# One-by-one convolutions of a Fourier mixture layer as four 64x64 matmuls, on units of two tiles

## The chip, the cores and the metric

The kernel runs on one core of a Trainium2 chip. The metric is the device time of one execution, in microseconds (us). The engines run side by side and are ordered by semaphores: TensorE (PE, matmuls into PSUM; PEld is its weight load), VectorE (DVE), ScalarE (ACT, activations), GpSimd (POOL) and SyncE (SP), which here only issues DMAs.

## What is computed

The input is x, 8 images of 64 channels by 192 x 192, float32. Two layers follow each other; the change is in the first.

```python
# layer 0
h = group_norm(x);  h = afno(h)              # Fourier mixing of 32x32 modes
h = h + x;          residual = h
h = group_norm(h)
feats  = gelu(conv1x1(h, fe_w, fe_b))        # 64 -> 64 channels
shared = sum over s<2  of gelu(conv1x1(feats, shared_w[s], shared_b[s])) / 2
gf = feats.mean over the image               # gate network: three small layers,
...                                          # scores of 16 experts, softmax of the best 4
gate_w[b, e]                                 # 4 of 16 are not zero in an image
out = shared + sum over e of gelu(conv1x1(feats, expert_w[e], expert_b[e])) * gate_w[:, e]
x = out + residual
# layer 1: a Mamba block over all pixels as one sequence, 16 states
```

## The kernel before

Both layers are in one program, the first in `layer0`. The images are taken one by one. An image's upper half lies on partitions 0 to 63 (the channels) and its lower half on 64 to 127, so a tile is 128 x 18432 float32; `big` holds it. Each one-by-one convolution is a 128 x 128 matmul with the 64 x 64 weight twice on the diagonal and zeros beside it. 18432 columns are 36 tiles of `PIX` = 512.

An image passes these stages:

1. `transform`, first loop (L368): eight chunks of 32 small matmuls, from x by rows (`xh`, loaded apart by `load_rows`), each chunk copied out in halves by ScalarE (L518) and VectorE (L629). Beside the copies VectorE takes the statistics of x (`statistics`, L615), 48 pieces: 18 of them during the image before, 8 in chunks 0 and 1, and the rest from chunk 2 on, ahead of which VectorE waits for all loads of x (`x_loaded[1]`). The aggregation is L643.
2. The Fourier stages, the sum into `big` (L678), squares for the second norm (L546).
3. Features (L449, L552): 36 matmuls into four PSUM banks in turn; ScalarE's gelu writes `feats` in the arena and adds up `fsum`.
4. `convolve`: 216 uses, each one tile with one weight. Uses 0 to 71 are the two shared convolutions, 72 to 215 the four chosen experts. One use is a matmul (L488) into one of seven PSUM banks (`PR`), a gelu into one of six buffers (L575, `GR`) and a multiply-add on VectorE (L774) into `big` (shared) or `acc` (experts).

The gate network is cut into small steps that are put between the uses by fixed lists: `PE_GATE_AT`, `ACT_GATE_AT` and `DVE_GATE_AT` say after which use an engine does its next step. Each engine works its instructions in order, so a step that waits holds all behind it. Two steps on ScalarE leave gelu's table (a sigmoid and an exponential). The last steps on VectorE are `choose`, which writes gate, pick and the bias, and `expert` four times (L749 to L751), which makes the weight of each chosen expert: a product of all 16 weights with a one-hot row, and a sum over 16 for each half of the partitions. Only after the fourth (`conv_done`) do the expert uses begin.

SP issues, in this order: for each pair of tiles, when its last expert is added, two stores of `acc` to the scratch in DRAM; after every second pair one `load_x` of the next image (2048 columns, two DMAs) into the part of `big` that is done; after pairs 10, 13 and 16 a `load_rows` into freed parts of the arena. With `X_FIRST` = 5, the first five loads are counted in `x_loaded[0]`, on which the 18 early statistics wait, and four in `x_loaded[1]`. At the end of an image VectorE waits for all stores (`u_stored`). The images run in a loop on each engine; TensorE's loop holds `convolve(b)` and `transform(b + 1)`, and VectorE and TensorE have their last image written out after the loop.

In the second layer the core works through 288 blocks of 1024 columns. It uses quarters already: four 64 x 64 matmuls, one for each quarter of the array, that read the two halves of the partitions and write to the two halves (`state_sum`, L1081).

## Time and profile before

| | |
|---|---|
| median of 3 runs | 18156.73 us (18137.17 to 18160.33) |
| profiled execution | 18163.81 us |
| its span, first to last instruction | 18161.9 us |
| TensorE busy, mean granted clock | 88%, 0.949 |
| VectorE / ScalarE / GpSimd busy | 92% / 65% / 81% |
| moved by DMA | 3743.66 MB, mean 206 GB/s |

The busy shares are means over both layers; the first layer ends at about 3314 us, and GpSimd has nothing to do in it. The granted clock is a share of 2.4 GHz: 1.0 is that level and 0.5 is 1.2 GHz. A float32 matmul has two records in the trace. A line with xN in a timeline holds N instructions in a row; its second number is the time from the first start to the last end.

### The profile page before, as it was taken

How to read it: one execution, taken by the hardware profiler on the slowest of the kernel's cores; microseconds unless marked ns; L12 is line 12 of the kernel's file. 1: busy time of each engine (PE TensorE's matmuls, PEld its weight loads, DVE VectorE, ACT ScalarE, POOL GpSimd, SP SyncE). 2: the span in 40 equal slices, each digit the busy share in tenths (PEclk: the TensorE clock that was granted, in tenths of full speed). 3: DMA queues.
4: the chain of work that ended last, by engine and by line, in shares of the span. 5: the costliest groups of instructions: out<-in, count | busy, mean ns of one | idle time of the engine just before them, and what ended most of it. 6: DMA issues, size and time to landing. Idle time of an engine off the chain costs nothing. (4 is left out here: it accounts for less than half of the span.)

```text
span 18161.9 us, 268863 instructions
## 1 busy us (share of the span) xinstructions
PE 16058.0 (88%) x73036; PEld 5952.3 (33%) x73036; DVE 16660.0 (92%) x11809; ACT 11770.7 (65%) x13477; POOL 14751.8 (81%) x6628
## 2 busy tenths in 40 slices
PE   8999999888888888888888888888888888888888
PEld 5666665222222222222222222222222222222222
DVE  5655666899999999999999999999999999999999
ACT  4655566666666666666666666666666666666666
POOL 0000000599999999999999999999999999999999
PEclk9888889999999999999999999999999999999999
DMA  3332222477777777777777777777777777777776
GB/s 79 81 75 66 63 63 61 159 240 238 238 238 237 236 238 241 237 237 237 238 236 238 240 239 237 238 238 237 237 239 240 237 238 238 238 237 237 241 237 218
DMA packets 1188464, 3743.66 MB, mean 206 GB/s; under 512 B 156768, under 2 KB 257232, under 8 KB 1178960
## 3 DMA queue, kind: packets, MB, share of 16 engines
q1 hardware_dynamic: 1188176, 3740.25, 64.2%
q8 instruction: 129, 2.11, 0.0%
q14 instruction: 159, 1.30, 0.0%
HBM read 3550.89 MB, written 188.74 MB: 206 GB/s over the span
## 5 line engine op out<-in xcount | busy, mean ns | idle before, releaser
L1366 POOL TENSOR_TENSOR m_hc<-m_h,m_hc 128x1024 f32<-128x1024 f32 x4608 | 10882.6, 2438 | 7.7 <-DVE m_h L1346 7.7
L1346 DVE TENSOR_TENSOR_SCAN m_h<-m_decay,m_h,m_slots 128x1024 f32<-128x1024 f32 x3168 | 7270.6, 2334 | 0.1
L1375 POOL TENSOR_TENSOR m_bsb<-m_du,m_bsb 128x1024 f32<-128x1024 f32 x1440 | 3550.6, 2466 | 3381.7 <-DVE m_du L1357 3381.0
L1081 PE MATMUL m_y_ps<-m_hc,m_ident 64*64 64x512 f32 x36864 | 4650.3, 619 | 98.8 <-POOL m_hc L1366 90.4
L1283 ACT ACTIVATE m_decay<-m_delta,m_a_neg 128x1024 f32<-128x1024 f32 x3168 | 3501.2, 1141 | 596.7 <-DVE m_h L1346 560.8
L1330 DVE TENSOR_TENSOR m_slots<-m_du,m_slots 128x1024 f32<-128x1024 f32 x3168 | 3751.0, 1218 | 116.5 <-PE m_slots L1073 113.2
L1073 PE MATMUL m_slots<-m_parts,m_sel 96*128 96x512 bf16 x6336 | 2057.2, 409 | 1568.1 <-DVE m_h L1346 1503.9
L1346 DVE TENSOR_TENSOR_SCAN m_h<-m_slots,m_h,m_bsb 128x1024 f32<-128x1024 f32 x1440 | 3351.5, 2327 | 0.4 <-ACT m_slots L1278 0.4
L1278 ACT ACTIVATE m_slots<-m_delta,m_a_neg 128x1024 f32<-128x1024 f32 x1440 | 1607.7, 1116 | 2550.0 <-DVE m_h L1346 2550.0
L1081 PEld LDWEIGHTS m_y_ps<-m_hc,m_ident 64*64 64x64 f32 x36864 | 1195.9, 134 | 2699.5 <-issue 2699.1
L1073 PEld LDWEIGHTS m_slots<-m_parts,m_sel 96*128 96x128 bf16 x6336 | 389.4, 98 | 4231.8 <-DVE m_h L1346 3601.9
L488 PE MATMUL f_ps<-f_arena,f_conv_w 128*128 128x512 f32 x3456 | 1533.3, 603 | 60.5 <-ACT f_g L575 21.5
L575 ACT ACTIVATE f_g<-f_ps,f_conv_b 128x512 f32<-128x512 f32 x1152 | 777.6, 688 | 273.6 <-PE f_ps L488 171.5
L488 PEld LDWEIGHTS f_ps<-f_arena,f_conv_w 128*128 128x128 f32 x3456 | 657.8, 193 | 891.0 <-issue 770.6
L1224 ACT ACTIVATE m_delta<-m_proj 128x1024 f32<-128x1024 f32 x288 | 294.7, 1023 | 820.3 <-PE m_proj L1126 820.3
L1183 ACT ACT_TABLE_LOAD x581 | 745.4, 1283 | 14.9 <-DVE m_w_skip L1322 4.6
L1122 PE MATMUL m_proj<-m_e_plus,m_ident 128*128 128x512 f32 x1152 | 738.5, 729 | 7.0 <-ACT m_e_plus L1220 7.0
L1100 PE MATMUL m_proj<-m_u,m_w_convA 128*128 128x512 f32 x1152 | 648.4, 645 | 89.0 <-DVE m_du L1357 68.6
L1203 ACT ACTIVATE m_e_abs<-m_proj,m_dt_b 128x1024 f32<-128x1024 f32 x288 | 320.7, 1114 | 528.4 <-PE m_proj L1116 528.4
L1123 PE MATMUL m_proj<-m_e_abs,m_ident 128*128 128x512 f32 x1152 | 623.3, 623 | 0.0
L1116 PE MATMUL m_proj<-m_xc,m_w_dt 128*128 128x512 f32 x1152 | 599.8, 602 | 0.0
L1125 PE MATMUL m_proj<-m_du,m_ident 128*128 128x512 f32 x1152 | 591.9, 595 | 0.0
(233 smaller groups left out, 18220.3 us busy)
## 6 DMA issues: line engine op xcount, KB each, us to landing
m_hc<-c_scratch SPq DMA_DIRECT2D x4608, 512.0 KB, 6.0
m_bsb<-b_scratch SPq DMA_DIRECT2D x1440, 512.0 KB, 5.1
m_u<-u_scratch SPq DMA_DIRECT2D x288, 256.8 KB, 4.0
m_u<-u_scratch SPq DMA_DIRECT2D x288, 256.5 KB, 3.6
f_big<-in_x_dram SPq DMA_DIRECT2D x144, 512.0 KB, 6.9
u_scratch<-f_acc SPq DMA_DIRECT2D x288, 256.0 KB, 3.2
m_ures<-u_scratch SPq DMA_DIRECT2D x576, 128.0 KB, 4.6
out_dram<-m_ost SPq DMA_DIRECT2D x576, 128.0 KB, 2.3
```

The source lines that it names most:

```text
L488: pe.matmul(ps[use % PR][:, :], conv_w[:, e, :], feats[:, i * PIX:(i + 1) * PIX], start=True, stop=True).then_inc(cv_ready, 1)
L575: act.activation(g_buf[use % GR], ps[use % PR][:, :], ACT.Gelu, bias=conv_b[:, e:e + 1]).then_inc(g_done, 1)
L1073: mm = pe.matmul(slots[:, n % 2, j * TOK:(j + 1) * TOK], sel[:, j * NS + n, :], parts[q][:, :], start=True, stop=True)
L1081: mm = pe.matmul(y_ps[j * C:(j + 1) * C, r, :], ident[r * C:(r + 1) * C, r * C:(r + 1) * C], hc[r * C:(r + 1) * C, n % RING, j * TOK:(j + ...
L1122: pe.matmul(proj[:, j, :], ident[:, :], e_plus[:, j, :], start=True, stop=False)
L1183: act.preload_act_table_set(name)
L1278: act.activation(slots[:, n % 2, :], delta[q][:, :, :].rearrange("p j t -> p (j t)"), ACT.Exp, scale=a_neg[:, n:n + 1]).then_inc(expy_done, 1)
L1283: act.activation(decay[:, n % A_RING, :], delta[q][:, :, :].rearrange("p j t -> p (j t)"), ACT.Exp, scale=a_neg[:, n:n + 1]).then_inc(exp_ ...
L1330: dve.tensor_tensor(slots[:, n % 2, :], du[q][:, :, :].rearrange("p j t -> p (j t)"), slots[:, n % 2, :], ALU.mult).then_inc(dbu_done, 1)
L1346: dve.tensor_tensor_scan(h[:, n, :], a, b, h[:, n, MAC - 1:MAC], ALU.mult, ALU.add).then_inc(scan_done, 1)
L1366: pool.tensor_tensor(hc[:, n % RING, :], h[:, n, :], hc[:, n % RING, :], ALU.mult).then_inc(hc_done, 1)
L1375: pool.tensor_tensor(b, du[q][:, :, :].rearrange("p j t -> p (j t)"), b, ALU.mult).then_inc(dbuy_done, 1)
```

## The change

Features and convolutions work on pairs of tiles (1024 columns, `PAIRS` = 18), and each matmul becomes four quarters: weight rows of one half of the partitions, 512 columns, into one half of one PSUM bank. `hh` and `t` are chosen so that the two halves of an output unit lie in two neighbouring banks. The gelu and the multiply-add then work on 1024 columns at once. So 36 feature units become 18, and 216 uses 108: 36 shared, 72 of experts. The order of the uses is by rounds of three pairs: for each round and each weight three pairs in turn. There are three slots of two PSUM banks and three gelu buffers of 1024 columns, all three outside the arena. The sums of the experts go into `big` in place, and the stores read `big`; `acc` is gone. So the loads of the next image's x wait for the stores of the round before, and the last two for the stores of the last round; VectorE no longer waits for them. `X_FIRST` becomes 4 and the early statistics follow uses 84 to 101, one each. The expert weights are made on GpSimd, with a product and four halvings by addition, and each has its own count of `conv_done`, so that the first use of expert k waits for expert k alone.

```diff
-SHARED_USES = N_PIX * SHARED
-USES = SHARED_USES + N_PIX * TOP_K
+USE = [(3 * g + k, e) for stage in (range(SHARED), range(SHARED, CONVS))
+       for g in range(PAIRS // 3) for e in stage for k in range(3)]
+SHARED_USES = PAIRS * SHARED
+USES = len(USE)
+SLOTS = 3
+ROUND = 3
-PE_GATE_AT = (3, 8, 13, 21, 28, 38, 44, 44)
-ACT_GATE_AT = (4, 9, 14, 22, 30)
+PE_GATE_AT = (1, 4, 7, 11, 15, 21, 25, 25)
+ACT_GATE_AT = (2, 5, 8, 12, 18)
+DVE_GATE_AT = {"attend": 9, "spread": 13, "rank": 16, "weigh": 19, "normalise": 23, "pick": 27}
-X_FIRST = 5
+X_FIRST = 4
-STAT_AT = USES - 3 * STAT_EARLY
+STAT_AT = 84
+        QUARTERS = ((0, 0), (1, 1), (1, 0), (0, 1))
...
# SP, in image()
+                loaded = 0
+                for g in range(PAIRS // ROUND):
+                    for k in range(ROUND):
+                        p = g * ROUND + k
+                        wait_summed(sp, b, max(u for u in range(USES) if USE[u][0] == p))
+                        for hh in range(2):
+                            sp.dma_start(u_dram[...], big[...]).then_inc(u_stored[g % 2], 16)
+                        if not last and p in rows_free:
+                            load_rows(b + 1, rows_free[p])
+                    if not last and g > 0:
+                        sp.wait_ge(u_stored[(g - 1) % 2], ...)
+                        while (loaded + 1) * XLOAD <= g * ROUND * 2 * PIX:
+                            load_x(b + 1, loaded)
+                            loaded += 1
+                if not last:
+                    sp.wait_ge(u_stored[1], b * (PAIRS * 16) + PAIRS * 16)
+                    while loaded < N_XLOAD:
+                        load_x(b + 1, loaded)
+                        loaded += 1
...
# TensorE, features; the convolutions alike, with conv_w[rows, e, rows] and feats
-                    pe.matmul(ps[4 + i % 4][:, :], fe_s[:, :], big[:, i * PIX:(i + 1) * PIX], start=True, stop=True).then_inc(fe_ready, 1)
+                for p in range(PAIRS):
+                    if p >= 2:
+                        pe.wait_ge(fe_done, b * PAIRS + p - 1)
+                    pe.sem_inc(quarters_begun, 1)
+                    for t, hh in QUARTERS:
+                        half = slice(hh * IMG_C, (hh + 1) * IMG_C)
+                        mm = pe.matmul(ps[4 + 2 * (p % 2) + hh][t * IMG_C:(t + 1) * IMG_C, :], fe_s[half, half],
+                                       big[half, (2 * p + t) * PIX:(2 * p + t + 1) * PIX], start=True, stop=True)
+                    mm.then_inc(fe_ready, 1)
+                    if e >= SHARED and (use < SHARED_USES + (CONVS - SHARED) * ROUND) and USE[use - 1][1] != e:
+                        pe.wait_ge(conv_done, b * TOP_K + (e - SHARED + 1))
...
# VectorE
+                    h = big[:, 2 * p * PIX:2 * (p + 1) * PIX]
+                    dve.scalar_tensor_tensor(h, g_buf[use % 3][:, :],
+                                             1 / SHARED if e < SHARED else gate[:, e - SHARED:e - SHARED + 1],
+                                             h, ALU.mult, ALU.add).then_inc(acc_done, 1)
+                    if not last and use >= STAT_AT:
+                        if done == 0:
+                            dve.wait_ge(x_loaded[0], b * (32 * X_LOADS[0]) + 64 * X_LOADS[0])
-                for i in range(2):
-                    dve.wait_ge(u_stored[i], b * (16 * PAIRS) + 16 * PAIRS)
...
# GpSimd, expert(k), after pick_done
+                    step(pool.tensor_tensor(prod, exp_w[:, :, :], pick[:, k, :].unsqueeze(2).to_broadcast([128, EXPERTS, IMG_C]), ALU.mult))
+                    for n in (8, 4, 2):
+                        step(pool.tensor_tensor(prod[:, 0:n, :], prod[:, 0:n, :], prod[:, n:2 * n, :], ALU.add))
+                    pool.tensor_tensor(conv_w[lo, SHARED + k, lo], prod[lo, 0, :], prod[lo, 1, :], ALU.add)
+                    ins = pool.tensor_tensor(conv_w[hi, SHARED + k, hi], prod[hi, 0, :], prod[hi, 1, :], ALU.add)
+                    ins.then_inc(conv_done, 1)
```

## Rows read from the trace of the kernel before

**Rows 1.** Busy time by stage: features, shared, experts, transform; last image and transition; layer two.

```profile
core 0: us, PE busy (x) PEld busy (x) DVE busy (x) ACT busy (x) POOL busy (x), PEclk, DMA share, GB/s
669.40:703.30 33.90, 33.05 (x72) 14.22 (x72) 0.16 (x2) 29.29 (x73) 0.00 (x0) 0.94 0.00 1
703.30:785.60 82.30, 76.03 (x176) 32.69 (x177) 69.38 (x109) 55.41 (x86) 0.00 (x0) 0.96 0.07 15
785.60:905.90 120.30, 120.30 (x312) 55.01 (x311) 110.77 (x163) 95.51 (x140) 0.00 (x0) 1.00 0.69 170
905.90:980.70 74.80, 68.76 (x485) 68.46 (x483) 21.18 (x38) 10.70 (x10) 0.00 (x0) 0.59 0.43 92
...
3113.30:3313.60 200.30, 191.64 (x448) 83.65 (x448) 175.40 (x252) 150.90 (x225) 0.00 (x0) 0.99 0.18 45
2944.20:2987.40 43.20, 41.97 (x487) 41.72 (x486) 21.43 (x40) 10.98 (x10) 0.00 (x0) 1.00 0.61 132
3400.00:18100.00 14700.00, 12909.83 (x60250) 3917.11 (x60248) 14564.11 (x8324) 9767.53 (x10329) 14696.03 (x6598) 0.97 0.73 238
```

**Rows 2.** Timeline of TensorE: start, length, line, shapes, count.

```profile
782.55 20.76 PE L488 MATMUL f_ps<-f_arena,f_conv_w 128*128 128x512 f32 x48
...
10018.62 2.81 PE L1081 MATMUL m_y_ps<-m_hc,m_ident 64*64 64x512 f32 x24
```

**Rows 3.** ScalarE: timeline of the squares, then groups by line (total, mean ns).

```profile
638.99 0.92 ACT L546 ACTIVATE f_acc<-f_big,f_gm 128x768 f32<-128x768 f32 x1
...
639.90 0.92 ACT L546 ACTIVATE f_acc<-f_big,f_gm 128x768 f32<-128x768 f32 x1
...
L1203 ACT ACTIVATE m_e_abs<-m_proj,m_dt_b 128x1024 f32<-128x1024 f32 x288 | 320.7, 1114 | 528.4 <-PE m_proj L1116 528.4
L575 ACT ACTIVATE f_g<-f_ps,f_conv_b 128x512 f32<-128x512 f32 x1152 | 777.6, 688 | 273.6 <-PE f_ps L488 171.5
L575 ACT ACT_TABLE_LOAD x16 | 20.5, 1283 | 0.3
```

**Rows 4.** Timeline of VectorE: multiply-adds, the ends of `rank`, statistics; a product's group.

```profile
723.99 2.49 DVE L774 SCALAR_TENSOR_TENSOR f_big<-f_g,f_big 128x512 f32<-128x512 f32 x4
...
731.57 0.15 DVE L713 TENSOR_TENSOR f_sc<-f_ps,f_g_b 16x16 f32<-16x16 f32 x1
...
733.84 0.69 DVE L774 SCALAR_TENSOR_TENSOR f_big<-f_arena,f_big 128x512 f32<-128x512 f32 x1 [0.19 <-DVE f_col L723]
...
785.57 1.41 DVE L774 SCALAR_TENSOR_TENSOR f_acc<-f_g,f_gate,f_big 128x512 f32<-128x512 f32 x2
...
801.49 0.75 DVE L774 SCALAR_TENSOR_TENSOR f_acc<-f_g,f_gate,f_big 128x512 f32<-128x512 f32 x1
...
921.10 1.90 DVE L615 BATCH_NORM_STATS2 f_st<-f_big 128x6 f32<-128x384 f32 x4
...
L1330 DVE TENSOR_TENSOR m_slots<-m_du,m_slots 128x1024 f32<-128x1024 f32 x3168 | 3751.0, 1218 | 116.5 <-PE m_slots L1073 113.2
```

**Rows 5.** VectorE's reductions for the expert weights, one of two equal lines.

```profile
L750 DVE TENSOR_REDUCE f_conv_w<-f_xh 64x64 f32<-64x1024 f32 x32 | 60.6, 1895 | 1.1
```

**Rows 6.** GpSimd's products in the second layer, groups by line.

```profile
L1366 POOL TENSOR_TENSOR m_hc<-m_h,m_hc 128x1024 f32<-128x1024 f32 x4608 | 10882.6, 2438 | 7.7 <-DVE m_h L1346 7.7
...
L1380 POOL TENSOR_TENSOR m_pc<-m_pc,m_sq 128x512 f32<-128x512 f32 x288 | 388.3, 1348 | 12.3 <-ACT m_sq L1266 12.3
```

**Rows 7.** Stretches of 3 us after an image's sums, as in rows 1.

```profile
906.00:909.00 3.00, 3.00 (x38) 3.00 (x37) 0.00 (x0) 0.00 (x0) 0.00 (x0) 1.00 1.10 261
...
921.00:924.00 3.00, 2.70 (x17) 2.71 (x18) 3.00 (x7) 0.00 (x0) 0.00 (x0) 0.50 1.12 206
```

**Rows 8.** Timelines of VectorE and TensorE at a transition, and at the last.

```profile
920.23 1.01 DVE L629 COPY f_arena<-f_ps 96x512 f32<-96x512 f32 x1 [14.39 <-issue]
...
921.30 25.86 PE L368 MATMUL f_ps<-f_dft_h,f_arena 96*96 96x64 f32 x160 [4.85 <-DVE f_arena L629]
...
2950.25 1.21 DVE L629 COPY f_arena<-f_ps 96x512 f32<-96x512 f32 x1 [6.03 <-DMA u_scratch<-f_acc]
...
2951.69 16.53 PE L368 MATMUL f_ps<-f_dft_h,f_arena 96*96 96x64 f32 x192
```

More of the change, by code:

```diff
@@ L209, in layer0 @@
         prod_b = sb("prod_b", [128, TOP_K, EXPERTS])
[L211 to L214 removed]
+        g_buf = [sb(f"g{i}", [128, 2 * PIX]) for i in range(3)]
         s_dc = sb("s_dc", [IMG_C, MODES])
@@ L757, in image @@
-                gate_step = {"attend": attend, "spread": spread, "rank": rank, "weigh": weigh, "normalise": normalise, "pick": choose,
-                             "expert0": lambda: expert(0), "expert1": lambda: expert(1), "expert2": lambda: expert(2),
-                             "expert3": lambda: expert(3)}
-                for use in range(USES):
-                    p, e, t = at_use(use)
-                    i = 2 * p + t
-                    if use == SHARED_USES:
-                        dve.wait_ge(conv_done, b + 1)
-                        assert own[0] == STEPS, own[0]
-                    dve.wait_ge(g_done, b * USES + use + 1)
-                    if use >= 2:
-                        dve.wait_ge(acc_done, b * USES + use - 1)
-                    if e == SHARED and t == 0 and p >= 2:
-                        dve.wait_ge(u_stored[p % 2], b * (16 * PAIRS) + 32 * (p // 2))
-                    h = big[:, i * PIX:(i + 1) * PIX]
-                    total = acc[p % 2][:, t, :]
-                    dve.scalar_tensor_tensor(h if e < SHARED else total, g_buf[use % GR], 1 / SHARED if e < SHARED else gate[:, e - SHARED:e - SHARED + 1],
-                                             h if e <= SHARED else total, ALU.mult, ALU.add).then_inc(acc_done, 1)
@@ new lines, in choose @@
+                    dve.tensor_reduce(conv_b[:, SHARED:CONVS], prod_b[:, :, :], AX.X, ALU.add).then_inc(pick_done, 1)
+                gate_step = {"attend": attend, "spread": spread, "rank": rank, "weigh": weigh, "normalise": normalise, "pick": choose}
+                done = 0
+                for use, (p, e) in enumerate(USE):
+                    dve.wait_ge(g_done, b * USES + use + 1)
+                    before = [u for u in range(use) if USE[u][0] == p]
+                    if before:
+                        wait_summed(dve, b, before[-1])
+                    h = big[:, 2 * p * PIX:2 * (p + 1) * PIX]
+                    dve.scalar_tensor_tensor(h, g_buf[use % 3][:, :],
+                                             1 / SHARED if e < SHARED else gate[:, e - SHARED:e - SHARED + 1],
+                                             h, ALU.mult, ALU.add).then_inc(acc_done, 1)
@@ L778, in image @@
                             gate_step[name]()
-                    if not last and use >= STAT_AT and (use - STAT_AT) % 3 == 0:
-                        if use == STAT_AT:
+                            assert name != "pick" or own[0] == STEPS, own[0]
+                    if not last and use >= STAT_AT:
+                        if done == 0:
                             dve.wait_ge(x_loaded[0], b * (32 * X_LOADS[0]) + 64 * X_LOADS[0])
-                        statistics((use - STAT_AT) // 3)
-                for i in range(2):
-                    dve.wait_ge(u_stored[i], b * (16 * PAIRS) + 16 * PAIRS)
+                        if done < STAT_EARLY:
+                            statistics(done)
+                            done += 1
+                assert last or done == STAT_EARLY, done
             dve.wait_ge(x_loaded[0], 32 * X_LOADS[0])
@@ L792, in _, with image, step, expert @@
             image(B - 1, True)
+        @block.gpsimd
+        def _(pool):
+            lo, hi = slice(0, 64), slice(64, 128)
+            def image(b):
+                own = [0]
+                def step(ins):
+                    own[0] += 1
+                    ins.then_inc(exp_step, 1)
+                    pool.wait_ge(exp_step, b * (4 * TOP_K) + own[0])
+                def expert(k):
+                    if k == 0:
+                        pool.wait_ge(pick_done, b + 1)
+                    step(pool.tensor_tensor(prod, exp_w[:, :, :], pick[:, k, :].unsqueeze(2).to_broadcast([128, EXPERTS, IMG_C]), ALU.mult))
[4 more added lines that the diff above has]
+                    ins.then_inc(conv_done, 1)
+                    pool.wait_ge(conv_done, b * TOP_K + (k + 1))
+                for k in range(TOP_K):
+                    expert(k)
+            with pool.Fori(0, B) as b:
+                image(b)
 def layer1(nc, semaphores, d, u_dram, out, tokens, image_tokens):
```

111 lines of the change are left out of this document (47 added, 64 removed).

## The prediction

> **What bounds the kernel now.** I read the time by stage first, because a mean over the span mixes limits. The first layer ends at 3313.6 us of the 18161.9 and has eight images of some 410 us; the second is not touched. In the stage rows of one image [rows 1] the reader is to see which engine has no gap. In the features (33.9 us) and in the expert convolutions (120.3 us) TensorE is busy to the end and at its higher clock. The shared convolutions (82.3 us) hold some 20 us that are neither (72 matmuls at the cost below are 62): there VectorE builds the expert weights. The next image's first transform (74.8 us) runs at a mean granted clock of 0.59, and the same stage before the last image, at 1.00, takes 43.2.
>
> Next, what one matmul costs. 48 records of L488 are 24 matmuls of 128x512 and take 20.76 us, 0.865 each [rows 2]. In the second layer three groups of four 64x64 quarters (24 records of L1081) take 2.81, 0.94 a group with the tail of the last one, which weighs eight times less in the row of 24. So four quarters of 512 columns cost about what one full matmul costs, 0.86 or a little more. A pair of tiles, 1.73 us now, then takes that once, and TensorE stops being the bound.
>
> **Features.** ScalarE is next. The trace has no gelu with an accumulator over 1024 columns; its nearest row is the 768-column square, with its accumulator read, at 0.91 us start to start [rows 3]. A 1024-column activation takes 1.114 us, so 256 columns more at (1.114 - 0.688) / 512 = 0.83 ns are 0.21, and a unit costs 1.13. 18 units are 20.3. The stage's start, with a table load and first matmuls below full clock (its mean is 0.94), is today 33.9 - 36 x 0.865 = 2.8; first units twice as long add some 0.6: 23.7. **Gain 33.9 - 23.7 = 10.2, times 8 = 82.**
>
> **Shared convolutions.** ScalarE's unit, without the read, is 1.114 at most. VectorE's multiply-add with a constant runs four in 2.49 us at 0.69 each, 0.60 start to start, 0.09 less than its length [rows 4]; no row has it over 1024 columns, but the product of that size takes 1.218, so less 0.09 it costs 1.13, and VectorE is the bound. 36 units are 40.8. Its 23 small gate steps stay: the eleven of `rank` take 733.84 - 731.57 = 2.27 with their waits, so 23 are 4.7. ScalarE leaves gelu's table twice, for two loads of 1.283 [rows 3] and a small activation, 2.8 us each time; the three buffers between it and VectorE hold a lead of one or two units, so I take 2 of each as seen, 4 in all. The order is now by units, and the other gate steps find two or three units (2 to 3 us) between producer and consumer, as many microseconds as before; I put 0.4 on them. Start-up is a matmul, a gelu and the semaphores around them, 0.86 + 1.11 and about 0.9 (an estimate). Sum 52.8. **Gain 82.3 - 52.8 = 29.5, times 8 = 236.** Half of it are the reductions alone that VectorE no longer does for the expert weights, 8 x 1.895 = 15.2 [rows 5].
>
> **Expert weights on GpSimd.** A product of 1024 columns takes 2.44 and one of 512 takes 1.35 [rows 6], so about 2.1 ns a column and 0.26 fixed: 2.44 + 1.35 + 0.8 + 0.5 + 2 x 0.4 and the semaphores are some 6 us an expert, ready 6, 12, 18 and 24 after `pick`. `pick` comes after use 27. Use 36 is due 8 x 1.13 = 9.1 later on VectorE and its matmul 2.2 before that (0.86, 1.11 and the semaphores); each next expert's first use is three units, 3.6 us, further: 6.9, 10.5, 14.1, 17.7. The last is 6 us late, and TensorE, behind it ScalarE and VectorE, waits for it: **cost 6**. Whether the two engines slow each other is not shown: beside GpSimd in the second layer VectorE always has one operand in PSUM, here `big` and `g_buf` are both in SBUF. Bounds: none, and all of GpSimd's 4 x 6 = 24 us with VectorE still. I take no more than the 6, since those GpSimd rows come from a stretch with VectorE busy 99% of the time [rows 1].
>
> **Expert convolutions.** 24 multiply-adds with a gate scalar start within 801.49 - 785.57 = 15.92 us while VectorE drains its lead, 0.663 each [rows 4]; 512 columns more add 1.13 - 0.60 = 0.53, so a unit costs 1.197, and 72 units 86.2. 18 statistics at 1.90 / 4 = 0.475 are 8.6. Then a new wait. `STAT_AT` is 84, and there VectorE waits for loads 0 to 3 of the next image. Load 3 is issued on SP in round 3 after the last store of that round, which is released by use 83. Ahead of it in the same queue are three stores (1.57 MB) and a row load (1.18 MB), with its own 1.05 it is 3.8 MB. The queues moved 206 to 261 GB/s when full [rows 7]; I take 225, nearer to the lower one, in which row loads weigh more. That is 16.9 us from use 81, plus 1.9 left of the round before (3.67 MB, 16.3 us, in a round of 14.4), less the 3.6 that VectorE still works: **a wait of 15.2 us**. Behind it on VectorE stand use 85 and all after it, so ScalarE stops three units later and TensorE too. Bounds: 1 us, if load 3 is served beside the older transfers, to 18 at 206 GB/s. Sum 86.2 + 8.6 + 6 + 15.2 = 116.0, **gain 4.3 in seven images**; the last has no statistics and no wait: its stages take 200.3 now, so 118.0 after the shared 82.3, and 86.2 + 6 = 92.2 then, **gain 25.8**.
>
> **The next transform.** Today VectorE returns at 920.23, 14.39 us after its last sum [rows 8]; where the loop is left it waited 6.03 for the stores, so 8.3 are the loop's own. TensorE stood 4.85 us for it in the third chunk, its granted clock fell from 1.00 to 0.50 (1.2 GHz), and a chunk then cost 25.86 / 2.5 = 10.3 instead of 16.53 / 3 = 5.5. So at six of seven transitions (idle 4.6 to 5.3); the seventh had no idle and kept the clock. The change drops the wait for the stores: VectorE returns 8.3 after the sums, chunk 2 begins at +9.3, chunk 4 ends at +25.8. But `x_loaded[1]` now counts five loads, and 7 and 8 go out only after the last stores. Left at the end are three stores, rows 4 and three loads, 5.9 MB from 2.4 before the end: 26.2 us, plus 4.3 left of round 4 (4.85 MB in a round of 17.3), so the loads land at +28.1. Four statistics (1.9) and the copy of chunk 3 (1.0) follow at +31, and row load 5, queued behind the loads, lands at +33.3. TensorE stands 7.5 us: longer than the 4.85 after which the clock was at the lower level. The last three chunks take 30.9, and a copy and five statistics (3.4) lead to the aggregation at +67.6. **Gain 7.2 at six transitions, loss 24.4 at the seventh: 19.** If the clock stays, the three chunks take 16.5 and the aggregation is at +53.2.
>
> **Sum.** 82 + 236 + 7 x 4.3 + 25.8 + 19 = 393; less 2 because three last stores, not one, are awaited before the second layer loads: 391. The profiled execution took 18163.8 (span 18161.9 and 1.9 around it), 7 over the median of the runs: 18163.8 - 391 = 17773, on the median 17766. I say **17765**, 2.2% less. Its own range, 17690 to 17840, takes in the bounds of the gate stalls and of the queue's rate.
>
> **Rivals.**
>
> *The wait of 15.2 is not there, or the clock stays up in the transform.* The first is worth 7 x 14.2 = 99, the second 7 x 14.4 = 101: **17665**. For the second: in the seventh transition TensorE held the clock through the same matmuls. Against both: one queue, and an idle time longer than those that lowered it. Chance 0.18.
>
> *GpSimd is kept out while VectorE runs.* Then no expert is ready before VectorE stops for it, four times: 24 us of standstill in place of 6, 18 x 8 = 144, **17910**. For it: VectorE works without a gap there, and the second layer's rows have other operands. Chance 0.17. The Trainium skill, SBUF — State Buffer, "Who interferes with whom", has a VectorE instruction with two SBUF inputs contend with a GpSimd instruction that reads SBUF; by that rule this is the case, or half of it, and no run here shows it yet.
>
> *The lower clock begins earlier.* After the 15.2 us standstill TensorE gets half work (0.86 in a unit of 1.67). If it enters the transform at the lower clock, eight chunks of 10.3 from 4.9 before the end put the aggregation at +81: 13.4 more at seven transitions, **17860**. Chance 0.12.
>
> *Slower: the quarters do not hold the clock in the convolutions.* At the lower level a unit costs 1.72, more than VectorE's 1.13 or 1.20, and TensorE is the bound again: features 18 x 1.72 + 3.4 = 34.4 against 33.9, shared 62 + 8 = 70 against 82.3, experts 124 + 11 for the two waits against 120.3, and the transform at +81 against +74.8. That is +9 an image; the last transition, +81 against 43.2, adds 32: 18161 + 100 = **18260**. It decides when more than some 70% of an image's 126 units run low: the units are 18 + 36 + 72, and 8 x 126 x 0.55 = 554 is lost if all do, 391 gained if none. For it: TensorE will be idle 25 to 30% of a unit; against it: 0.97 over the second layer, which is full of quarters and gaps [rows 1]. Chance 0.07.
>
> **How the numbers follow.** Forecast 0.46. 0.46 + 0.18 + 0.17 + 0.12 + 0.07 = 1. The range reaches to the fast rival's lower half and over the GpSimd rival: 17620 to 17930. 0.2%, 36 us, is about what a measurement of this kernel tells from no change. Faster has the forecast and the first three rivals, 0.93, less 0.02 for several of them at once: 0.91. Slower is 0.06 of the last rival, and the rest, 0.03, is the same.
>
> **What will show it.** Features 23 to 24 us with ScalarE busy and 18 gelus; shared stage about 53; VectorE idle some 15 us after use 84, released by the load of `big`; GpSimd's products near 2.4 us, or far longer if the two engines collide; TensorE idle 5 to 9 us before chunk 5 and then 10.3 a chunk; group of four quarters 0.86 start to start in L488's place. Wrong it would be if that is 1.7 or more at the higher clock, if the queue does not serve in order, or if 1024-column instructions cost twice the 512-column ones with no fixed part saved.

## The result, and the profile after

The changed kernel takes **17951.1 us** (median of 4 runs, 17942.2 to 17961.9), the kernel before it 18155.2 (4 runs). The ratio is 0.989, with a 95% interval of 0.9872 to 0.9907. The forecast was 17765, with a range to 17930: the kernel is faster, but by 204 us instead of 390, and outside the range.

The profiled execution of the changed kernel has a span of 17940.1 us, 221.8 less than before (the medians are 204 apart). By stage, over all eight images, in us, from the stage starts in the two timelines:

| stage | gain forecast | gain measured |
|---|---|---|
| features | 82 | 72 |
| sums (shared and experts), seven images | 237 | 120 |
| sums, last image | 55 | 37 |
| transform to the aggregation, seven transitions | 19 | -32 |
| aggregation to features | 0 | 19 |
| start, and handover to the second layer | -2 | 6 |

First the stage rows of one image after, as in [rows 1]. The stretches are: features; shared up to `pick`; from `pick` until GpSimd is through; experts up to the wait; the wait; statistics; the first and the later part of the transform.

```profile
core 0: us, PE busy (x) PEld busy (x) DVE busy (x) ACT busy (x) POOL busy (x), PEclk, DMA share, GB/s
621.97:646.78 24.81, 20.73 (x144) 4.55 (x144) 0.16 (x2) 22.10 (x37) 0.00 (x0) 0.93 0.01 2
646.78:694.90 48.12, 36.75 (x276) 12.16 (x280) 36.72 (x53) 37.86 (x40) 0.00 (x0) 0.89 0.01 1
694.90:734.80 39.90, 21.55 (x120) 5.80 (x124) 29.74 (x18) 17.27 (x16) 34.66 (x24) 0.70 0.05 12
734.80:797.40 62.60, 46.91 (x356) 10.79 (x348) 47.98 (x40) 46.28 (x42) 0.00 (x0) 0.93 0.75 199
797.40:812.00 14.60, 9.70 (x56) 2.35 (x56) 14.53 (x18) 8.83 (x8) 0.00 (x0) 0.70 0.01 2
812.00:833.40 21.40, 15.77 (x135) 7.23 (x136) 21.40 (x24) 13.46 (x13) 0.00 (x0) 1.00 0.92 228
833.40:844.70 11.30, 10.17 (x78) 10.04 (x77) 1.41 (x4) 3.35 (x3) 0.00 (x0) 0.66 1.01 274
844.70:909.40 64.70, 63.51 (x394) 63.35 (x394) 20.09 (x36) 7.52 (x7) 0.00 (x0) 0.50 0.55 118
```

Two rows stand out. In the third VectorE does 18 instructions in 39.90 us beside a busy GpSimd. In the last the granted clock is 0.50 throughout, while in [rows 1] the whole transform had a mean of 0.59 and the last one 1.00.

VectorE's timeline shows two of its waits between the gate steps ahead of `pick`, then the multiply-adds of the third stretch, and the wait for x load 3 (the bracket is the idle time before the row and who ended it).

```profile
664.63 1.22 DVE L781 SCALAR_TENSOR_TENSOR f_big<-f_g,f_big 128x1024 f32<-128x1024 f32 x1 [2.21 <-ACT f_g L601]
...
669.29 1.23 DVE L781 SCALAR_TENSOR_TENSOR f_big<-f_g,f_big 128x1024 f32<-128x1024 f32 x1 [1.09 <-ACT f_g L601]
...
694.83 14.69 DVE L781 SCALAR_TENSOR_TENSOR f_big<-f_g,f_big 128x1024 f32<-128x1024 f32 x8
709.44 5.34 DVE L781 SCALAR_TENSOR_TENSOR f_big<-f_g,f_gate,f_big 128x1024 f32<-128x1024 f32 x3
718.75 3.18 DVE L781 SCALAR_TENSOR_TENSOR f_big<-f_g,f_gate,f_big 128x1024 f32<-128x1024 f32 x2 [3.97 <-ACT f_g L601]
...
734.77 1.28 DVE L781 SCALAR_TENSOR_TENSOR f_big<-f_g,f_gate,f_big 128x1024 f32<-128x1024 f32 x1 [4.50 <-ACT f_g L601]
...
797.47 0.56 DVE L641 BATCH_NORM_STATS2 f_st<-f_big 128x6 f32<-128x384 f32 x1 [14.54 <-DMA f_big<-in_x_dram]
```

Eight multiply-adds take 14.69 us, 1.83 each, where ahead of `pick` they are 1.13 to 1.17 apart. GpSimd's timeline of the same image shows the other side: the first and the last expert.

```profile
694.96 2.85 POOL L820 TENSOR_TENSOR f_xh<-f_exp_w,f_pick 128x1024 f32<-128x1024 f32 x1 [345.10 <-DVE f_conv_b L771]
697.89 5.18 POOL L822 TENSOR_TENSOR f_xh<-f_xh 128x512 f32<-128x512 f32 x3
703.15 1.18 POOL L823 TENSOR_TENSOR f_conv_w<-f_xh 64x64 f32<-64x64 f32 x1
704.38 1.21 POOL L824 TENSOR_TENSOR f_conv_w<-f_xh 64x64 f32<-64x64 f32 x1
...
731.03 0.32 POOL L824 TENSOR_TENSOR f_conv_w<-f_xh 64x64 f32<-64x64 f32 x1
```

An expert takes up to 10.6 us, and the four are ready 10.7, 20.4, 27.6 and 36.5 us after `pick`, not 6, 12, 18 and 24.

TensorE's timeline shows the transform, first at the second transition, then at the seventh. It answers to [rows 8].

```profile
828.69 5.91 PE L380 MATMUL f_ps<-f_dft_h,f_xh 96*96 96x64 f32 x67 [0.47 <-ACT f_g L601]
835.72 8.94 PE L380 MATMUL f_ps<-f_dft_h,f_xh 96*96 96x64 f32 x61 [1.13 <-issue]
...
2741.92 11.09 PE L380 MATMUL f_ps<-f_dft_h,f_xh 96*96 96x64 f32 x128 [0.47 <-ACT f_g L601]
...
2753.18 16.53 PE L380 MATMUL f_ps<-f_dft_h,f_arena 96*96 96x64 f32 x192 [0.17 <-ACT f_arena L542]
2778.25 20.74 PE L380 MATMUL f_ps<-f_dft_h,f_xh 96*96 96x64 f32 x128 [8.54 <-DMA f_xh<-in_x_dram]
```

At the second, 1.13 us pass in the middle of chunk 1 in which TensorE waits for nothing that the profile shows. The clock, 1.00 ahead of it, is 0.50 a few microseconds behind it, as the stretches of 2 us show, and every later chunk costs 10.24 us.

```profile
834.00:836.00 2.00, 0.87 (x11) 0.74 (x10) 0.00 (x0) 0.00 (x0) 0.00 (x0) 1.00 0.98 346
836.00:838.00 2.00, 2.00 (x21) 2.00 (x20) 1.40 (x2) 0.88 (x1) 0.00 (x0) 0.75 0.85 212
838.00:840.00 2.00, 2.00 (x15) 2.00 (x14) 0.00 (x0) 1.87 (x3) 0.00 (x0) 0.50 1.11 263
```

Six transitions have such a gap, 1.13 to 1.69 us. The seventh has none: there the clock holds until TensorE waits 8.54 for row load 5, and the aggregation is 65.9 us behind the last sum instead of 75 to 77.

### The profile page after: what moved, and what is told of

It reads as the page before. It is cut to its first block, busy times and chain, and to the rows that moved or that the text cites. A ratio compares the mean times of both kernels' runs of the same rounds, so it can differ in the third digit from the quotient of the medians.

```text
span 17940.1 us, 271689 instructions
## 1 busy us (share of the span) xinstructions
PE 15485.1 (86%) x77068; PEld 5511.1 (31%) x77068; DVE 16390.0 (91%) x10849; ACT 11499.8 (64%) x12325; POOL 15017.8 (84%) x6820
## 4 chain that ended last, share of the span: by engine, by line
POOL 41%; issue 20%; DMA 10%; DVE 4%; SPq 3%; PE 3%; ACT 1%; POOLq 1%; DVEq 0%; ACTq 0%
POOL m_hc L1406 27%; POOL m_bsb L1415 12%; DMA m_hc<-c_scratch 10%; DVE m_h L1386 4%; POOL m_ost L1425 1%; SPq L1087 1%; POOL m_pc L1420 1%; SPq L1048 1%; PE m_slots L1113 1%; SPq L1049 1%; PE m_y_ps L1121 1%; PE m_proj L1162 0%; SPq L1072 0%; PE m_proj L1163 0%; PE m_proj L1165 0%
## 5 line engine op out<-in xcount | busy, mean ns | idle before, releaser
L1415 POOL TENSOR_TENSOR m_bsb<-m_du,m_bsb 128x1024 f32<-128x1024 f32 x1440 | 3496.8, 2428 | 156.2 <-DVE m_du L1397 154.8
L820 POOL TENSOR_TENSOR f_xh<-f_exp_w,f_pick 128x1024 f32<-128x1024 f32 x32 | 77.9, 2434 | 2724.4 <-DVE f_conv_b L771 2722.6
L512 PE MATMUL f_ps<-f_arena,f_conv_w 64*64 64x512 f32 x6912 | 988.7, 677 | 353.0 <-ACT f_g L601 177.2
L601 ACT ACTIVATE f_g<-f_ps,f_conv_b 128x1024 f32<-128x1024 f32 x864 | 940.3, 1115 | 458.2 <-PE f_ps L512 233.9
L1264 ACT ACTIVATE m_delta<-m_proj 128x1024 f32<-128x1024 f32 x288 | 295.0, 1024 | 815.3 <-PE m_proj L1166 815.3
L781 DVE SCALAR_TENSOR_TENSOR f_big<-f_g,f_gate,f_big 128x1024 f32<-128x1024 f32 x576 | 729.0, 1321 | 87.6 <-ACT f_g L601 87.1
L1162 PE MATMUL m_proj<-m_e_plus,m_ident 128*128 128x512 f32 x1152 | 700.3, 694 | 7.0 <-ACT m_e_plus L1260 7.0
```

The costliest lines, as they stand in the source:

```text
L512: mm = pe.matmul(ps[2 * (use % SLOTS) + t][hh * IMG_C:(hh + 1) * IMG_C, :], conv_w[rows, e, rows], feats[rows, (2 * p + hh) * PIX:(2 * p + ...
L601: act.activation(g_buf[use % 3][:, :], v, ACT.Gelu, bias=conv_b[:, e:e + 1]).then_inc(g_done, 1)
L781: dve.scalar_tensor_tensor(h, g_buf[use % 3][:, :], 1 / SHARED if e < SHARED else gate[:, e - SHARED:e - SHARED + 1], h, ALU.mult, ALU.add ...
L1415: pool.tensor_tensor(b, du[q][:, :, :].rearrange("p j t -> p (j t)"), b, ALU.mult).then_inc(dbuy_done, 1)
```

## The experiments

Times are medians; the ratio is to the kernel before, run on the same chip, with its 95% interval. The kernel before took 18145 to 18163 us in these sessions, so rows that differ by less than some 20 us are not told apart. "T" is the end of an image's last sum, and "+75" is 75 us behind it.

| kernel | us | ratio |
|---|---|---|
| changed | 17951 | 0.989 (0.9872 to 0.9907) |
| three loads first | 17856 | 0.9834 (0.9818 to 0.9851) |
| no back jumps | 17968 | 0.9892 (0.9875 to 0.9908) |
| weights on VectorE | 17968 | 0.9892 (0.9876 to 0.9909) |
| GpSimd beside | 18077 | 0.9955 (0.9938 to 0.9972) |
| rows first | 17842 | 0.983 (0.9814 to 0.9847) |
| loads held | 17816 | 0.9821 (0.9804 to 0.9837) |
| weights by tree | 17894 | 0.9859 (0.9842 to 0.9875) |
| held, no back jumps | 17716 | 0.9755 (0.974 to 0.977) |
| the same, tree | 17651 | 0.9725 (0.9711 to 0.9738) |
| five loads early | 17608 | 0.9699 (0.9686 to 0.9712) |
| GpSimd long (one run) | 18594 | - |
| GpSimd in the transform (one run) | 17963 | - |

**1. Three loads first.** The wait at use 84.

```diff
-X_FIRST = 4
-STAT_EARLY = 18
+X_FIRST = 3
+STAT_EARLY = 16
```

> The changed kernel (17951 us) with two numbers altered: the early statistics need x loads 0 to 2 instead of 0 to 3, and there are 16 of them instead of 18; the other two are taken in the transform. Theory 1: VectorE's 14.54 us after use 84 are a wait for load 3 alone. Load 2 has landed by then, so the wait goes (under 1 us left), the last sum comes 14.5 us earlier in seven images, and as the queue stands still for some 14 us while VectorE waits, the later loads come earlier by the same time: 17951 - 7 x 14.5 = 17850. The transform still runs its chunks at 10.24 us, because the clock falls there after TensorE's gap in chunk 1, not for the standstill before. Theory 2: the queue is the limit, and the wait comes back in the transform as a wait for the later x loads and rows: 17930 to 17951. Theory 3: the standstill itself brings the lower clock; without it the chunks are 5.5 us and 13 to 24 us more are gained in each transform: 17690 to 17760.

Measured 17856, 95 us less. VectorE's timeline has no idle time at use 84 any more:

```profile
734.19 27.59 DVE L781 SCALAR_TENSOR_TENSOR f_big<-f_g,f_gate,f_big 128x1024 f32<-128x1024 f32 x23
761.69 0.56 DVE L641 BATCH_NORM_STATS2 f_st<-f_big 128x6 f32<-128x384 f32 x1
```

T comes some 14.5 us earlier. All seven transitions still have a gap (0.77 to 2.40 us) and an aggregation at +76 to +79. Theory 1 holds: the wait was real, and the lower clock does not come from it.

**2. No back jumps.** VectorE's and ScalarE's image loops written out.

```diff
-            with dve.Fori(0, B - 1) as b:
+            for b in range(B - 1):
...
-            with act.Fori(0, B) as b:
+            for b in range(B):
```

> The changed kernel with the image loops of VectorE and ScalarE written out, so that neither jumps back between two images; TensorE, SyncE and GpSimd keep their loops. Theory 1: in six of seven transitions VectorE returns 3.15 us after its last sum and TensorE has a gap of 1.1 to 1.7 us in chunk 1, and right behind it the granted clock is 0.50; in the seventh, where those loops are left, VectorE returns after 0.97, TensorE has no gap, and the clock is 1.00 for five chunks, with the aggregation 65.9 us after the last sum instead of 76. Then all seven go as the seventh: 6 x 10.1 = 61 us less, 17890. Theory 2: TensorE's gap is its own, or the clock falls because its work was half a unit before; then the chunks stay at 10.24 and only VectorE's 2.2 us may go, off the path: 17940 to 17951.

Measured 17968, not less than the changed kernel. VectorE returns after 0.97 us everywhere, as expected, but TensorE's gap stays in five of seven transitions. In TensorE's timeline a transition without it stands ahead of one with it:

```profile
457.51 11.33 PE L380 MATMUL f_ps<-f_dft_h,f_xh 96*96 96x64 f32 x128 [0.47 <-ACT f_g L601]
468.68 16.48 PE L380 MATMUL f_ps<-f_dft_h,f_arena 96*96 96x64 f32 x192
492.65 20.74 PE L380 MATMUL f_ps<-f_dft_h,f_xh 96*96 96x64 f32 x128 [7.49 <-DMA f_xh<-in_x_dram]
...
831.18 5.91 PE L380 MATMUL f_ps<-f_dft_h,f_xh 96*96 96x64 f32 x67 [0.48 <-ACT f_g L601]
838.21 8.89 PE L380 MATMUL f_ps<-f_dft_h,f_xh 96*96 96x64 f32 x61 [1.13 <-issue]
```

Without the gap the aggregation came at +64.7 and +66.9, with it at +75 to +77. So the gap is not VectorE's jump (theory 1 falls on its cause), and with the same half-busy units ahead the clock does hold where there is no gap (theory 2 falls on its second reason). What the two transitions give back is lost elsewhere: each features stage is some 0.9 us longer, and the stage between aggregation and features takes 101 us instead of 94 in three images instead of one.

**3. Weights on VectorE, and GpSimd beside them.** The first undoes the GpSimd part alone; the second adds GpSimd's 24 instructions again with nobody waiting for them.

```diff
+                    step(dve.tensor_tensor(prod, exp_w[:, :, :], pick[:, k, :]..., ALU.mult))
+                    dve.tensor_reduce(conv_w[lo, SHARED + k, lo], prod[lo, :, :]..., AX.X, ALU.add)
+                    ins = dve.tensor_reduce(conv_w[hi, SHARED + k, hi], prod[hi, :, :]..., AX.X, ALU.add)
...
+                pool.wait_ge(conv_done, b * TOP_K + TOP_K)
+                    step(pool.tensor_tensor(spare, exp_w[:, :, :], pick[:, k, :]..., ALU.mult))
```

> The changed kernel with the expert weights back on VectorE, each a product and two reductions (1.22 + 1.90 + 1.90 = 5.05 us), after uses 27, 29, 31 and 33; GpSimd does nothing in this layer. Theory 1, VectorE and GpSimd slow each other: VectorE's multiply-adds behind the gate are 1.13 to 1.20 us apart from the first one on, against 1.83 beside GpSimd now. From pick to the end of the disturbance the changed kernel takes 39.9 us for 19 units that would take 22.2, so 17.7 are lost in an image; here VectorE pays 4 x 5.05 = 20.2 instead, 2.5 more in each of eight images: 17970. Theory 2, GpSimd is only late and the multiply-adds are slow for something else (a 1024-column multiply-add with a gate scalar at that place): they stay near 1.8, and 19 units take 34 and the weights 20: 18070 or more.

> The kernel with the expert weights on VectorE, and beside it GpSimd does the same 24 instructions for an image once more, after the weights are ready, into a buffer that nobody reads: nobody waits for it. Theory 1, the two slow each other: beside them VectorE's multiply-adds are some 1.8 us apart instead of 1.2, GpSimd takes 30 to 36 us as in the changed kernel, and VectorE loses a third of that, 10 to 12 us in each of eight images: 80 to 96 us over the kernel with the weights on VectorE. Theory 2, only GpSimd's lateness costs: no more than 10 us over it.

Measured 17968 and 18077. The first is as theory 1 said (17970; so close is partly luck): 20 us an image of VectorE's own work cost as much as GpSimd's "free" work, and its multiply-adds are at most 1.20 apart from the first one on. The second is the price of contention without any lateness: 109 us, **13.6 an image**, more than the 80 to 96 expected. Its rows of VectorE and of GpSimd:

```profile
741.54 49.50 DVE L791 SCALAR_TENSOR_TENSOR f_big<-f_g,f_gate,f_big 128x1024 f32<-128x1024 f32 x32
```
```profile
746.20 2.77 POOL L827 TENSOR_TENSOR f_arena<-f_exp_w,f_pick 128x1024 f32<-128x1024 f32 x1
749.04 5.18 POOL L829 TENSOR_TENSOR f_arena<-f_arena 128x512 f32<-128x512 f32 x3
```

32 multiply-adds take 49.50 us; at 1.197 they would take 38.3.

**4. GpSimd long, and GpSimd in the transform.** Which work of VectorE collides. Both start from the weights on VectorE; GpSimd makes products of 1024 columns into a spare buffer, 56 from the weights on, or 24 from T on. The diff shows the products alone.

```diff
+                for k in range(N_IDLE):
+                    step(pool.tensor_tensor(spare, exp_w[:, :, :], pick[:, k % TOP_K, :]..., ALU.mult))
```

> The kernel with the expert weights on VectorE by reductions, and beside it GpSimd runs 56 products of 1024 columns for an image into a buffer that nobody reads, from the ready weights to some 20 to 40 us into the next transform. Theory 1: VectorE is slowed only where it has two inputs in SBUF: the multiply-adds with a gate scalar go from 1.20 to some 1.8 us, the statistics (one input in SBUF) stay at 0.47 and the copies of the transform (input in PSUM) at 1.03. Theory 2: GpSimd slows whatever VectorE does: statistics to 0.7 and copies to 1.5.

> The kernel with the expert weights on VectorE by reductions (17968), and GpSimd runs 24 products of 1024 columns from each last sum on, beside the next transform, into a buffer that nobody reads. There VectorE has copies with their input in PSUM (1.02 to 1.03 us alone) and statistics with one input in SBUF (0.475 start to start, 0.54 long alone); beside multiply-adds with two inputs in SBUF the same products took 2.69 and the multiply-adds 2.41 instead of 1.27. Theory 1: only two SBUF inputs collide: copies stay 1.03, statistics 0.475, GpSimd's product at 2.44 or less, time as without, 17968 within 20. Theory 2: any work of VectorE collides: copies and statistics go up by half or more beside GpSimd, and its products stay near 2.7.

In the long run the two alternate one to one. Timelines of VectorE and GpSimd:

```profile
816.11 136.43 DVE L791 SCALAR_TENSOR_TENSOR f_big<-f_g,f_gate,f_big 128x1024 f32<-128x1024 f32 x48
```
```profile
810.37 141.09 POOL L827 TENSOR_TENSOR f_arena<-f_exp_w,f_pick 128x1024 f32<-128x1024 f32 x50 [308.71 <-DVE f_conv_w L778]
```

A multiply-add every 2.84 us and a product every 2.82: more than the 1.8 expected. The products ended ahead of the statistics, so the second half of that expectation had to be seen in the transform. Groups of VectorE and GpSimd there (total, mean ns):

```profile
L642 DVE BATCH_NORM_STATS2 f_st<-f_big 128x6 f32<-128x384 f32 x29 | 13.9, 537 | 1.6 <-DMA f_big<-in_x_dram 1.6
L656 DVE COPY f_arena<-f_ps 96x512 f32<-96x512 f32 x8 | 8.2, 1029 | 54.8 <-PE f_ps L380 51.6 <-issue 3.2
```
```profile
L827 POOL TENSOR_TENSOR f_arena<-f_exp_w,f_pick 128x1024 f32<-128x1024 f32 x24 | 45.6, 1900 | 336.7 <-DVE f_big L791 334.9
```

Statistics (542 ns without GpSimd, mean of all) and copies (1019) are as before, and the product takes 1.90 us. So, among the forms tried here, the price is paid by the one with two inputs in SBUF. Alone the two cost 1.20 + 1.90 = 3.10, together 2.83: they hardly overlap. The Trainium skill, SBUF — State Buffer, "Who interferes with whom", says that a VectorE instruction with two SBUF inputs and a GpSimd instruction that reads SBUF contend, and that one with at most one SBUF input, outside VectorE's two-port modes, does not; these rows agree with both halves.

**5. Rows first, then loads held.** Row loads 5 to 7 ahead of the last x loads; then also x loads 4 to 8 held until chunk 2 of the next image is through. Both start from the three loads first. The diff leaves out the groups of the late statistics and SyncE's image loop, which is written out in both.

```diff
-                        while (loaded + 1) * XLOAD <= g * ROUND * 2 * PIX:
+                        while (loaded + 1) * XLOAD <= g * ROUND * 2 * PIX and loaded < 4:   # rows first: < 6
...
                 if not last:
+                    late_rows(b + 1)
                     sp.wait_ge(u_stored[1], b * (PAIRS * 16) + PAIRS * 16)
```

> The kernel with three loads first, and at the transition SyncE issues row loads 5, 6 and 7 ahead of x loads 6, 7 and 8 instead of behind them; VectorE takes its late statistics in four groups, each behind its own loads, so that no copy of a chunk waits for x load 8; SyncE's image loop is written out. Seen so far in 35 transitions of five kernels: where TensorE has a gap of 0.59 us or more in chunk 1 (32 - 5 cases) the chunks cost 10.24 and the aggregation is at +75 to +79 from the last sum; where it has none or 0.32, the clock stays up until TensorE waits 7.5 to 10 us for row load 5, and the aggregation is at +65 to +67. Theory 1: the gap decides, it is TensorE's code that comes late beside a full data queue, and the queue is as full as before: gap and half clock stay, and at that clock no row load was late, so 17856, within 20. Theory 2: the order of the loads is what limits the transform: the aggregation comes at +48 in all seven, 17856 - 7 x 28 = 17660.

> The kernel with the rows first, and x loads 4 to 8 held back until the next image's chunk 2 is through (behind row load 7), so that at the last sum the data queue holds only the last stores and row load 4. Theory 1: TensorE's gap in chunk 1 comes from the full data queue, beside which its code arrives late; here the queue is nearly empty there, the gap goes, the clock stays at 1.00, the chunks cost 5.5 us, the held loads land some 37 us after the last sum, and the aggregation is at +48 to +52 instead of +77: 17856 - 7 x 27 = 17670. Theory 2: the gap comes from the code itself (its place or length) or the clock falls for the half-busy units before: gap or half clock stay, aggregation at +77 to +80, 17850 to 17880.

The 35 transitions that the first expectation speaks of have 30 gaps of 0.59 us or more, not 27, and five without. Rows first: 17842, and seven gaps out of seven; the order of the loads limits nothing while the clock is low. Loads held: 17816, not 17670. Over the 12.8 us ahead of T the queues are busy 0.53 of the time instead of 1.05, TensorE's gap is gone in all seven, and VectorE returns after 0.97 to 1.02 us though its loop still jumps back.

The traces also name what TensorE waits for in its gap. Around T a packet of 16 KiB moves on an instruction queue (q8 in the DMA view; that it is TensorE's is read from the times below). Four transitions, in us from T:

| kernel, transition | packet lands | TensorE stands from | and goes on |
|---|---|---|---|
| changed, second | +0.82 | +1.19 | +2.31 |
| changed, seventh | -1.10 | no gap | |
| three loads first, second | +1.99 | +1.19 | +3.59 |
| loads held, second | -3.89 | no gap | |

Over the eleven timed kernels with quarters there are 77 transitions. In 46 TensorE stands in chunk 1, for 0.30 to 2.40 us; in all 46 that packet lands 0.00 to 1.99 behind T, and TensorE goes on 1.22 to 1.61 after it. In the other 31 it lands 0.35 or more ahead of T. Where the loads are held as here it starts 4.7 ahead of T, beside full queues from 2.4 ahead to 0.6 behind. So the gap is TensorE's code, late beside full data queues, as theory 1 had it.

But the clock falls all the same, 7 to 10 us behind T, and the aggregation stays at +75 to +77. Timelines of TensorE and ScalarE show why:

```profile
793.12 11.09 PE L387 MATMUL f_ps<-f_dft_h,f_xh 96*96 96x64 f32 x128
804.90 9.14 PE L387 MATMUL f_ps<-f_dft_h,f_arena 96*96 96x64 f32 x69 [0.69 <-ACT f_arena L549]
```
```profile
802.53 1.28 ACT L549 ACT_TABLE_LOAD   x1 [7.08 <-issue]
803.83 1.92 ACT L549 ACTIVATE f_arena<-f_ps 96x512 f32<-96x512 f32 x2
```

ScalarE returns late from its own jump, loads a table, and chunk 2 waits 0.60 to 0.89 us for its copy. Theory 1 was right on the gap and wrong that nothing else stood behind it.

**6. Held, no back jumps.** Experiments 2 and 5 together, each of which left the clock low.

> The kernel with the loads held (17816 us), and VectorE's and ScalarE's image loops written out. With the loads held TensorE's gap for its code and VectorE's late return are gone, yet the clock falls 8 to 15 us after the last sum: ScalarE returns 7.1 us after its last gelu (5.0 after the last sum) and loads a table for 1.28, and chunk 2 waits 0.60 to 0.89 us for its copy. In the kernel with the loops written out ScalarE had no table load there and returned at once. Theory 1 (any idle time of TensorE of some 0.6 us or more in the first chunks brings the lower clock): without that wait all seven transforms keep 1.00 to their end, as row load 5 is no longer late either; chunks of 5.5 us, held loads land some 37 us after the last sum, the aggregation at +47 to +52 instead of +76: 17816 - 7 x 27 = 17630. Theory 2 (the half-busy units before the transform bring the lower clock, and the gaps only go with it): the clock falls in most of the seven all the same: 17790 to 17816.

Measured 17716. (In the kernel with the loads held the clock falls 7 to 10 us behind T, not 8 to 15.) The granted clock is 1.00 over the chunks in seven of seven. Stretches ahead of and behind a T at 779.1:

```profile
700.00:779.00 79.00, 66.16 (x511) 18.31 (x503) 78.91 (x76) 64.68 (x59) 0.00 (x0) 1.00 0.66 180
779.00:790.00 11.00, 11.00 (x133) 11.00 (x131) 3.00 (x5) 3.13 (x3) 0.00 (x0) 1.00 0.97 277
790.00:800.00 10.00, 10.00 (x120) 10.00 (x119) 3.29 (x5) 1.94 (x2) 0.00 (x0) 1.00 1.11 247
800.00:810.00 10.00, 10.00 (x120) 10.00 (x120) 2.06 (x2) 1.22 (x3) 0.00 (x0) 1.00 1.08 247
```

The aggregation comes at +54 to +60, not at +47 to +52: the queues are full over the stretches shown (shares of 0.97 to 1.11), the held loads land late, and 16 statistics follow them. So of 186 us expected here 100 came; the written-out loops also cost about 0.9 us in each features stage, as in experiment 2.

**7. Weights by tree.** A product and a tree of additions on VectorE, first alone, then on the kernel of experiment 6.

```diff
+                    step(dve.tensor_tensor(prod, exp_w[:, :, :], pick[:, k, :]..., ALU.mult))
+                    for n in (8, 4, 2):
+                        step(dve.tensor_tensor(prod[:, 0:n, :], prod[:, 0:n, :], prod[:, n:2 * n, :], ALU.add))
```

> The kernel with the expert weights on VectorE, but in GpSimd's form: a product and a tree of additions (512, 256, 128 columns, then two of 64) instead of two reductions of 1.9 us. By its rows so far a 1024-column product takes 1.22 and a 512-column one about 0.69, so an expert costs some 1.22 + 0.69 + 0.4 + 0.3 + 0.4 = 3.0 us instead of 5.05. Theory 1 (what is lost in the changed kernel is the contention of VectorE and GpSimd): 4 x 2.05 x 8 = 66 less than with the reductions, 17968 - 66 = 17902, and 49 less than the changed kernel. Theory 2 (the stage is bound by TensorE's or ScalarE's restart behind the weights, not by VectorE's work): within 20 of 17968.

> The same kernel, with the expert weights on VectorE by product and tree, and nothing on GpSimd. Theory 1 (each cause has its own price): the tree takes 57 us off as it did from the changed kernel (17951 to 17894): 17630 - 57 = 17575 if the clock stays, 17760 if it doesn't. Theory 2 (the prices overlap: what VectorE gains behind the gate is lost again as a wait for the data queue, which has less time for the same bytes): no more than 20 less than the kernel before it.

Measured 17894, 57 less than the changed kernel, and 17651, 65 less than the kernel of experiment 6. An expert costs 3.3 us (1.22 + 1.48 + 0.22 + 0.22 and the waits between them). The two prices add up. The second forecast, 17575, was missed by what experiment 6 had missed.

**8. Five loads early.** One x load more ahead of T.

```diff
+                        while (loaded + 1) * XLOAD <= g * ROUND * 2 * PIX and loaded < 5:
```

> The kernel with the loads held, no back jumps and the weights by tree (17651 us), with five x loads ahead of the last sum instead of four: load 4 goes out in the last rounds, where the queues are busy 0.72 of the time, and loads 5 to 8 are held. The late statistics wait for (3, 4) behind chunk 1, (5, 6) behind chunk 6 and (7, 8) behind chunk 7. In the kernel before it TensorE stands 5.2 to 8.2 us at the end of the transform for a copy that is queued on VectorE behind a wait for loads 4 and 5, and VectorE then waits 5.8 us for the last three loads. Theory 1: load 4 fits in the gaps, TensorE's code still comes in time, the chunks stay at 5.5 us, the last load lands some 4.5 us earlier and 11 statistics follow it instead of 16: aggregation at +50 instead of +57 to +61, 17651 - 7 x 8 = 17595. Theory 2: one load more is enough to bring TensorE's gap and the lower clock back in some or all transitions: aggregation at +70 to +77 there, 17651 + 7 x 15 = 17760 if in all.

Measured **17608**, 3.0% below the kernel before, and the fastest. Forecast were 17595. No gap came back: the queues are busy 0.81 to 0.92 of the 12.8 us ahead of T, and the packet of code still lands 1.8 to 3.2 ahead of T. The aggregation is at +48.4 to +54.3.

## Why the prediction was wrong

*Features:* 24.4 to 24.9 us against 23.7. Right, with an eighth of the gain missing, 10 us.

*Shared convolutions up to `pick`:* 46.0 to 48.3 us, mean 47.5, against 52.8 - 8 x 1.13 = 43.8. The unit of 1.13 held. The excess is 3.7 x 8 = 30 us, most of it the gate stalls, which were mis-sized: VectorE's idle times between its first multiply-add and `pick` sum to 7.3 us in the image shown (6.4 to 7.4 in the eight), against 4.4. All but 0.2 us of it is ended by ScalarE; how much its two table detours make and how much the small gate products was not taken apart. The start-up, 3.7 us in this image against 2.9, has a smaller part.

*Expert weights on GpSimd:* this is the step that failed, and the largest. That the two engines slow each other was given bounds of none and 24 us and taken as none, "since those GpSimd rows come from a stretch with VectorE busy 99% of the time" [rows 1]. That stretch has other operands, as the prediction itself said. GpSimd's price alone was well estimated: where VectorE waits for it, the product takes 1.90, the three additions 3.47 and the last ones 0.32 each, some 6 us with the semaphores. Beside multiply-adds with two SBUF inputs it is up to 10.6, and VectorE pays too. The stage from `pick` to T takes 138.3 us in the mean of seven images against 125.0 forecast, and 117.6 in the last against 101.2: 110 us in all; GpSimd beside the finished weights, with nobody waiting, cost 109. The rival of GpSimd being kept out had the right cause; instead of standing still GpSimd alternates with VectorE, for some three quarters of the price that the rival gave.

*Expert convolutions:* right apart from that. Units are 1.20 apart once GpSimd is through, a unit with a statistic takes 1.66, and the new wait at use 84 is 14.54 us against 15.2, for load 3 as said; taking it away gave back 95 us.

*The next transform:* the second step that failed, 51 us (32 lost instead of 19 gained). The forecast kept the clock up until TensorE waits 7.5 us ahead of chunk 5. That describes the seventh transition (8.54, aggregation at +65.9 against +67.6). In the other six TensorE waited 1.13 to 1.69 us for code in chunk 1, a wait that the forecast did not have, and the clock fell in that chunk. The rival of the earlier lower clock came near in size (+81 against +75 to +77), but by luck, as it had not the cause: the clock is 1.00 when the transform is entered, and the standstill at use 84 can go without changing anything. Of the 77 transitions, TensorE is idle 0.58 to 2.40 us in the first three chunks in 51 (44 for code, 7 for ScalarE's copy), and all 51 ran at 0.50 soon after; in 26 it has at most 0.32 there, and all 26 ran their first five chunks at 1.00. The kernel before met the transform from a TensorE that had been busy to the end, and its clock fell only with the wait of 4.6 to 5.3 at six transitions. VectorE's return, forecast at 8.3 us, was 3.1 to 3.6; why it became shorter is open.

*Not forecast:* 19 us between aggregation and features and 6 at the ends were gained. Most of the 19 is luck rather than the change: in the kernel before three of eight images took 102 us there instead of 92 to 95, in the changed kernel one of eight 101 instead of 93 to 94, and in those the granted clock was 0.50 for longer in the middle of the stage. The other kernels with quarters have none to three such images; what decides it was not tried.

The slower rival did not come: where the units run without a standstill, their stretches have a mean granted clock of 0.89 to 1.00. The profile names no releaser of TensorE's gap ("issue"); that it is code arriving late rests on the landing times of experiment 5, and that it goes with full queues on the loads held. The Trainium skill, Runtime: NRT & Kernel Launch, "Instruction fetch mechanics", says that each engine refills its code in blocks of 16 KiB through a DMA queue of its own and that this is mostly hidden. The packets of 16 KiB fit, and the gap is the part not hidden; a second instruction queue (q14) moves packets of 8 KiB here. Which part the half-busy units ahead of the gap have in the fall of the clock was not tried apart, so that is open.

## What to carry to other kernels

Work on GpSimd that reads SBUF was free here only beside VectorE instructions with at most one SBUF input; beside two-input ones, count both engines' times one after the other (2.83 us for 1.20 and 1.90), and compare with a cheaper form on VectorE. When a change takes TensorE from full to half busy, look at the next stage for idle times that did not matter before: here a microsecond in the first chunks nearly doubled the cost of every chunk behind it. Queue depth at a stage change is worth planning: holding back five loads looked like a delay and was part of a gain.

## What the runs showed of the hardware

A 1024-column GpSimd product takes 1.90 us beside PSUM copies and statistics, 2.41 (after) to 2.44 (before) in the second layer (why it is longer there was not tried), and is started every 2.82 us beside two-input multiply-adds, which go from 1.20 to 2.84 us apart. With a jump back in its loop VectorE's next copy starts 2.2 to 4.5 us after its last sum beside full queues, and 0.97 to 1.02 beside half-empty ones; without a jump it is 0.97 beside full ones too. ScalarE's jump leaves 7.0 to 7.3 us from its last gelu even beside half-empty queues, and a table load of 1.28 that the written-out loop does not have. A packet of TensorE's code that lands late costs TensorE an idle time that ends 1.22 to 1.61 us after the landing.
